# First transfers on one queue, cond and bias as rows, and row 0's second half behind the last down product

### Which function is being tuned?

```python
x = x + L0(x)    # x @ W_base.T + b_base + 2 * sum_e cond[b,e] * (x @ As[e].T) @ Bs[e].T   (8 experts, rank 16)
x = x + L1(x)    # softmax(cond), the top 2 of 8 experts, weights w; mlp = (gelu(x@gate) * (x@up)) @ down, I = 512
                 # sum_k w_k * mlp(x, expert k)  +  mlp(x, shared)
x = x + L2(x)    # x @ (sum_g cond[b,g] * weight[g] * mask).T + bias
x = x + L3(x)    # the same with weights of its own
```

### What does the change do?

At the start, x of row 0 is the first transfer of the SP queue, followed by lora_b (in pieces of 256 bytes, 256 of them, where 512 pieces of 128 bytes were) and W_base, which was on the ACT queue. `cond` and the bias of layer 0 come as one row each on one partition; TensorE spreads `cond` over the partitions and turns the bias into a column. lora_b is transposed on VectorE in blocks of 32x32 where TensorE did it, and lora_a is brought into the same order by a matmul with a permuted identity. The top-2 indices are found after `w0_eff` of row 0.

At the end, the down products of the steps 21 and 22 go in halves into the banks of the last product, so that `x2_part` is formed two steps earlier. The output product of row 0's second half goes behind the last down product. ScalarE and GpSimd finish row 0's first half and VectorE the second; the outputs are stored from both queues.

```diff
         def _(sp):
             x_v = x.rearrange("b (p n) d -> b p n d", n=NT)
-            sp.dma_start(b_nat[:], lora_b.rearrange("e (q l) r -> q e (l r)", l=BL)).then_inc(lora_b_in, 16)
             sp.dma_start(x_nat[:, 0], x_v[0]).then_inc(x_in[0], 16)
+            sp.dma_start(b_nat[:].rearrange("p e h r -> p e (h r)"),
+                         lora_b.rearrange("(e0 e2) (ol oh) r -> (e2 ol) e0 (oh r)", e0=E0, oh=OH)).then_inc(lora_b_in, 16)
+            sp.dma_start(wbase_sb[:], w_base).then_inc(wbase_in, 16)
             sp.dma_start(w_raw[:, 0, 0], shared_gate).then_inc(w_in[0][0], 16)
...
         def _(act):
-            act.dma_start(cond_row[:].rearrange("p b e -> p (b e)"),
-                          cond.rearrange("b e -> (b e)").partition_broadcast(P)).then_inc(condrow_in, 16)
             act.dma_start(a_sb[:], lora_a.rearrange("e r c -> (e r) c")).then_inc(lora_a_in, 16)
-            act.dma_start(wbase_sb[:], w_base).then_inc(wbase_in, 16)
-            act.dma_start(bias0[:], b_base.rearrange("(p a) -> p a", a=1)).then_inc(bias0_in, 16)
+            act.dma_start(cond_nat[:], cond.rearrange("(a b) e -> a (b e)", a=1)).then_inc(cond_in, 16)
+            act.dma_start(bias0_row[:], b_base.rearrange("(a p) -> a p", a=1)).then_inc(bias0_in, 16)
...
+            cond_all = cond_ps.rearrange("p (b e) -> p b e", b=B)
+            dve.wait_ge(cond_ps_ready, 1)
+            dve.wait_ge(select_step, 2)
+            nc.vector.tensor_tensor(cond_own[:], cond_all, own_group[:].to_broadcast([P, B, E]), ALU.mult) \
                 .then_inc(select_step, 1)
+            nc.vector.tensor_copy(cond_row[:], cond_all).then_inc(cond_row_ready, 1)
+            dve.wait_ge(select_step, 3)
+            nc.vector.reduce_sum(lora_scale[:], cond_own[:], AX_X).then_inc(select_step, 1)
...
+            dve.wait_ge(lora_b_in, 16)
+            nc.vector.transpose(bT[:].rearrange("p (l h) -> p h l", h=OH),
+                                b_nat[:].rearrange("p e h r -> p h e r")).then_inc(bT_ready, 1)
+            dve.wait_ge(a_ps_ready, 1)
+            dve.wait_ge(select_step, 4)
+            nc.vector.tensor_scalar(a_w[:, 0], a_ps[:, 0:P], lora_scale[:, 0:1], None, ALU.mult).then_inc(a_w0_ready, 1)
...
+            dve.wait_ge(bias0_ps_ready, 1)
+            nc.vector.tensor_copy(bias0[:], bias0_ps).then_inc(bias0_ready, 1)
+            layer0_weight(0)
             dve.wait_ge(topk_step, B)
             nc.vector.tensor_tensor(top_dif[:], top_val[:, :, 1:2], top_val[:, :, 0:1], ALU.subtract) \
                 .then_inc(topk_step, 1)
...
-            dve.wait_ge(bias23_ready, 1)
-            output(0, 0)
-
-            dve.wait_ge(down_done, LAST)
-            dve.wait_ge(x1_ready, 2)
-            nc.vector.tensor_tensor(x2_part[:], acc_ps[1][:], x1[:, 1], ALU.add).then_inc(x2_part_ready, 1)
+                if s == LAST - 1:
+
+                    dve.wait_ge(down_done, SUMMED + 1)
+                    dve.wait_ge(x1_ready, 2)
+                    nc.vector.tensor_tensor(x2_part[:], acc_ps[1][:], x1[:, 1], ALU.add).then_inc(x2_part_ready, 1)
...
+            dve.wait_ge(bias23_ready, 1)
+            output(0, 1)
             for half in TAIL_ORDER:
                 output(1, half)
...
             keep_busy(BUSY_AT_START)
+            pe.wait_ge(order_ready, 1)
+            pe.wait_ge(lora_a_in, 16)
+            mm(a_ps[:, 0:P], order[:], a_sb[:], start=True, stop=True).then_inc(a_ps_ready, 1)
+
+            pe.wait_ge(ones_ready, 1)
+            pe.wait_ge(cond_in, 16)
+            mm(cond_ps, ones_row[:], cond_nat[:], start=True, stop=True).then_inc(cond_ps_ready, 1)
+            keep_busy(4 * P)
...
             transpose_x(0, range(0, NT // 2))
             transpose_x(0, range(NT // 2, NT))
+
+            pe.wait_ge(bias0_in, 16)
+            pe.wait_ge(cond_row_ready, 1)
+            mm(bias0_ps, bias0_row[:], ones_row[:, 0:1], start=True, stop=True).then_inc(bias0_ps_ready, 1)
             layer0_base(0)
             layer0_lora(0)
...
+            def down_apart(s):
+
+                b, k = UNITS[s // NC]
+                ws, c, i = weight_set(b, k), s % NC, s % H_SLOTS
+                cols = slice(c * P, (c + 1) * P)
+                pe.wait_ge(w_lo_ready, 3 * ws + 3)
+                pe.wait_ge(h_hi_ready, s + 1)
+                if s == SUMMED + 1:
+
+                    pe.wait_ge(gelu_done, STEPS - 1)
+                    pe.wait_ge(h_lo_ready, s + 1)
+                for half in TAIL_ORDER:
+                    mm(last_ps[half][:, 0:T // 2], w_hi[:, ws, 2, cols], h_hi[:, i, HALVES[half]],
+                       start=s == SUMMED + 1, stop=False)
+                for half in TAIL_ORDER:
+                    mm(last_ps[half][:, 0:T // 2], w_lo[:, ws, 2, cols], h_hi[:, i, HALVES[half]], start=False, stop=False)
+                pe.wait_ge(h_lo_ready, s + 1)
+                for half in TAIL_ORDER:
+                    last = mm(last_ps[half][:, 0:T // 2], w_hi[:, ws, 2, cols], h_lo[:, i, HALVES[half]],
+                              start=False, stop=False)
+                last.then_inc(down_done, 1)
...
-                if s == OUT0_AT + 2:
+                if s - LAG == LAST:
+                    down_last()
+
                     pe.wait_ge(bias23_ready, 1)
                     output(0, 1)
-                if s - LAG == LAST:
-                    down_last()
+                elif s - LAG > SUMMED:
+                    down_apart(s - LAG)
                 else:
                     down(s - LAG)
```

More of the change, by code:

```diff
@@ L58, in cond_resid_kernel @@
     NSETS = 1 + 2 * B
-    BL = 2
-    Q = P // BL
+    E0 = 2
+    E2 = E // E0
+    OH = 4
+    OL = P // OH
+    assert E0 * R == 32 and OL == 32
     def weight_set(b, k):
@@ L75, in cond_resid_kernel @@
         ident = sb("ident", [P, P])
+        order = sb("order", [P, P])
         tiny = sb("tiny", [P, 2])
@@ L81, in cond_resid_kernel @@
         a_sb = sb("a_sb", [P, D])
-        b_nat = sb("b_nat", [Q, E, BL * R])
+        b_nat = sb("b_nat", [P, E0, OH, R])
         wbase_sb = sb("wbase_sb", [P, D])
-        b_lr = sb("b_lr", [Q, BL, E, R])
         bT = sb("bT", [P, P])
@@ L88, in cond_resid_kernel @@
         cond_own = sb("cond_own", [P, B, E])
-        cond_col = sb("cond_col", [P, B])
         lora_scale = sb("lora_scale", [P, B])
@@ L93, in cond_resid_kernel @@
         w0_lo = sb("w0_lo", [P, P], F32R)
+        bias0_row = sb("bias0_row", [1, P])
         bias0 = sb("bias0", [P, 1])
+        cond_nat = sb("cond_nat", [1, B * E])
+        ones_row = sb("ones_row", [1, P])
         cond_row = sb("cond_row", [P, B, E])
@@ L138, in cond_resid_kernel @@
         busy_ps = acc_ps[1]
-        bT_ps = misc_ps
         xT_ps = [[gate_ps[0], gate_ps[1]], [acc_ps[1], acc_ps[1]]]
+        a_ps = up_ps[1]
+        cond_ps = misc_ps[:, 0:B * E]
+        bias0_ps = misc_ps[:, B * E:B * E + 1]
         w0_ps = [up_ps[0], misc_ps]
@@ L150, in cond_resid_kernel @@
         x_in = [sem(f"x_in{b}") for b in range(B)]
-        condrow_in = sem("condrow_in")
+        cond_in = sem("cond_in")
         lora_a_in = sem("lora_a_in")
@@ L155, in cond_resid_kernel @@
         bias0_in = sem("bias0_in")
+        bias0_ps_ready = sem("bias0_ps_ready")
+        bias0_ready = sem("bias0_ready")
         w_in = [[sem(f"w_in{s}_{m}") for m in range(3)] for s in range(NSETS)]
@@ L164, in cond_resid_kernel @@
         ident_ready = sem("ident_ready")
+        ones_ready = sem("ones_ready")
+        cond_ps_ready = sem("cond_ps_ready")
+        cond_row_ready = sem("cond_row_ready")
+        order_ready = sem("order_ready")
+        a_ps_ready = sem("a_ps_ready")
         xT_ps_ready = sem("xT_ps_ready")
         xT_ready = sem("xT_ready")
-        b_lr_ready = sem("b_lr_ready")
-        bT_ps_ready = sem("bT_ps_ready")
         bT_ready = sem("bT_ready")
@@ L208, in cond_resid_kernel @@
         out_raw_ready = sem("out_raw_ready")
-        out01_ready = sem("out01_ready")
-        out01_done = sem("out01_done")
+        out00_ready = sem("out00_ready")
+        act_out_done = sem("act_out_done")
         SPLIT_AT = {1 + 3 * n + m: (ws, m) for n, ws in enumerate(range(1, NSETS)) for m in range(3)}
@@ L219, in cond_resid_kernel @@
         LAST = STEPS - 1
+        SUMMED = LAST - 3
         def x1_columns(b, half):
@@ L229, in cond_resid_kernel @@
         HALVES = [slice(0, T // 2), slice(T // 2, T)]
-        BUSY_AT_START = 35 * P
+        BUSY_AT_START = 18 * P
         block = ctx.enter_context(nc.Block())
@@ L268, in _ @@
             first, second = slice(0, NT // 2), slice(NT // 2, NT)
-            sp.wait_ge(out_ready, 1)
+            sp.wait_ge(out00_ready, 1)
             sp.dma_start(out_v[0][:, first], out_sb[:, 0, first]).then_inc(out_done, 16)
@@ L272, in _ @@
             sp.dma_start(out_v[1][:, second], out_sb[:, 1, second]).then_inc(out_done, 16)
-            sp.wait_ge(out_ready, 3)
-            sp.dma_start(out_v[1][:, first], out_sb[:, 1, first]).then_inc(out_done, 16)
```

(96 more changed lines are left out.)

### What did one profiled run look like?

The page is one execution under the profiler, slowest core; times in us unless marked ns, Lnnn a source line. Parts: engine busy times, 40 slices in busy tenths (PEclk is TensorE's granted clock), DMA queues, the critical chain, the costliest instruction groups (busy, mean ns, idle before and its releaser), DMA issues.

```text
span 65.6 us, 1111 instructions
## 1 busy us (share of the span) xinstructions
PE 61.3 (93%) x309; PEld 51.0 (78%) x309; DVE 48.5 (74%) x97; ACT 37.6 (57%) x73; POOL 25.5 (39%) x28
## 2 busy tenths in 40 slices
PE   5989989999999999999999999999999999999830
PEld 5978768788888888888888888888888888888520
DVE  0163396787698686499999979979899945949650
ACT  0374336699987983997778664446644665060200
POOL 4010179378758577867655940000007000000400
PEclk9999999999999999999999999999999999999999
DMA  0798999999999300000000000000000000000224
GB/s 0 98 230 235 368 336 354 329 300 290 304 342 330 94 2 0 5 5 0 0 0 0 0 0 0 0 10 0 0 0 0 0 0 0 0 0 0 80 97 142
DMA packets 8708, 6.48 MB, mean 99 GB/s; under 512 B 1408, under 2 KB 7168, under 8 KB 8704
## 3 DMA queue, kind: packets, MB, share of 16 engines
q1 hardware_dynamic: 7984, 6.16, 32.1%
q10 hardware_dynamic: 720, 0.27, 1.8%
HBM read 5.91 MB, written 0.52 MB: 98 GB/s over the span
## 4 chain that ended last, share of the span: by engine, by line
PE 80%; DMA 8%; DVE 4%; ACTq 2%; issue 1%; ACT 1%; DVEq 0%
PE up_ps L642 9%; PE up_ps L648 8%; PE gate_ps L645 8%; PE up_ps L645 8%; DMA bias<-in_L_cond_b_base 8%; PE acc_ps L661 8%; PE acc_ps L658 8%; PE acc_ps L659 8%; PE gate_ps L642 8%; PE gate_ps L648 8%; DVE w_hi L443 1%; DVE out_sb L516 1%; PE up_ps L684 1%; ACTq L334 1%; ACT x_hi L357 1%
## 5 line engine op out<-in xcount | busy, mean ns | idle before, releaser
L288 POOL TENSOR_TENSOR w_lo<-w_raw,w_hi 128x512 fp32r<-128x512 f32 x15 | 19.4, 1294 | 11.0 <-ACT w_hi L350 7.8
L377 ACT ACTIVATE gelu_g<-gate_ps 128x512 f32<-128x512 f32 x24 | 14.3, 600 | 15.1 <-PE gate_ps L648 14.4
L510 DVE TENSOR_TENSOR h_lo<-up_ps,h_hi 128x512 fp32r<-128x512 f32 x23 | 15.7, 682 | 0.2
L502 DVE SCALAR_TENSOR_TENSOR up_ps<-up_ps,route_w,gelu_g 128x512 f32<-128x512 f32 x15 | 11.4, 758 | 5.5 <-PE up_ps L648 5.2
L370 ACT ACTIVATE h_hi<-up_ps 128x512 fp32r<-128x512 f32 x23 | 13.7, 595 | 0.6 <-DVE up_ps L500 0.6
L642 PE MATMUL up_ps<-x_hi,w_hi 128*128 128x512 f32 x24 | 9.3, 394 | 0.3 <-DVE w_hi L443 0.3
L658 PE MATMUL acc_ps<-h_hi,w_hi 128*128 128x512 f32 x23 | 9.4, 409 | 0.0
L648 PE MATMUL up_ps<-x_lo,w_hi 128*128 128x512 f32 x24 | 9.2, 390 | 0.0
L645 PE MATMUL gate_ps<-x_hi,w_lo 128*128 128x512 f32 x24 | 9.2, 390 | 0.0
L645 PE MATMUL up_ps<-x_hi,w_lo 128*128 128x512 f32 x24 | 9.2, 389 | 0.0
L661 PE MATMUL acc_ps<-h_lo,w_hi 128*128 128x512 f32 x23 | 9.0, 391 | 0.0
(11 more groups left out here) (104 smaller groups left out, 77.1 us busy)
## 6 DMA issues: line engine op xcount, KB each, us to landing
w_raw<-in_L_cond_skill_gate SPq DMA_DIRECT2D x4, 256.0 KB, 4.3
w_raw<-in_L_cond_skill_up SPq DMA_DIRECT2D x4, 256.0 KB, 4.8
w_raw<-in_L_cond_skill_down SPq DMA_DIRECT2D x4, 256.0 KB, 5.1
gw<-in_L_cond_weight SPq DMA_DIRECT2D x2, 512.0 KB, 6.3
x_nat<-in_x SPq DMA_DIRECT2D x2, 256.0 KB, 4.7
out<-out_sb SPq DMA_DIRECT2D x3, 128.0 KB, 1.7
w_raw<-in_L_cond_shared_gate SPq DMA_DIRECT2D x1, 256.0 KB, 5.2
w_raw<-in_L_cond_shared_up SPq DMA_DIRECT2D x1, 256.0 KB, 5.5
```

The lines of the kernel that those rows point to most:

```text
L288: nc.gpsimd.tensor_tensor(w_lo[:, ws, m], w_raw[:, ws, m], w_hi[:, ws, m].bitcast(F32), ALU.subtract).then_inc(w_lo_ready, 1)
L377: nc.scalar.activation(gelu_g[:, s % GELUS], gate_ps[s % GATES][:], ACT.Gelu_apprx_tanh) \
L502: nc.vector.scalar_tensor_tensor(up[:], up[:], route_w[:, b, k - 1:k], gelu_g[:, s % GELUS], ALU.mult, ALU.mult).then_inc(h_ready, 1)
L510: nc.vector.tensor_tensor(h_lo[:, s % H_SLOTS], up_ps[s % UPS][:], h_hi[:, s % H_SLOTS].bitcast(F32), ALU.subtract).then_inc(h_lo_ready, 1)
```

### How fast was the old version?

| what | value |
|---|---|
| time, median of three executions | 67.13 us |
| the profiled execution: its own time, and its span | 67.37 us, 65.6 us |
| busy share of the span: PE, PEld, DVE, ACT, POOL | 93%, 78%, 74%, 57%, 39% |
| the chain that ended last, by engine | PE 80%, DMA 8%, DVE 4%, ACTq 2% |
| DMA packets, and of these under 512 B | 8708, 1408 |
| granted TensorE clock | full in all 40 slices |

### What was predicted before the run?

The prediction took the head up to the first up product and the tail behind the last down products to set the end, with waits almost wholly through TensorE. Sum: 67.13 - 0.6 - 0.45 = 66.1 us, 65.4 to 66.8 in 8 of 10 cases.

### Did it help?

The edit cost 4.0% of the run time.

| | before | after |
|---|---|---|
| time, median of four executions | 67.06 us | 70.05 us (69.32 to 70.61) |
| ratio to before, 95% interval | | 1.0395 [1.0335, 1.0455] |
| profiled execution: time, span | 67.37, 65.6 us | 70.29, 68.3 us |
| first up product starts (timeline) | 9.53 us | 12.64 us |
| last addition ends (timeline) | 63.41 us | 66.07 us |

The kernel became slower by 3.0 us; 66.1 us was predicted, with 65.4 to 66.8 us as the range. The ratio is formed from the fast executions alone, without the slowest of each kernel (68.79 and 70.61 us), so it is not the quotient of the two medians.

The account below looks back on a forecast made before the run.

Parts of the forecast that it names:

- The wait for the bias: Head: with the bias landing earlier, x_hi could begin near 7.05 us instead of 7.58; counted as 0.45 us.
- Earlier transfers: Head: fewer transfer pieces let x and the gate weights land earlier, though the gate transfer is fourth on its queue; 0.15 us.
- The head: Stretch up to the first up product, at 9.53 us before: that product comes 0.6 us earlier, between 0.2 and 1.0.
- The late fetch of the experts: Head: the new selection issues the expert fetch later; taken as inside its slack.
- The end: Tail: row 0's second half, moved behind the last down product, runs while VectorE forms x2T, so 0.45 us go.
- The way to a slower kernel: Gate and up weights about 1 us later, late fetch stalling ScalarE: head loses 1.5 us, 68.2 us; over 2% slower: 0.05.

### Why was the prediction wrong?

The main cause is a line of the change for which the prediction had no term: the filler at the start, matmuls of ones whose result nobody reads, was cut from 35 matmuls to 18. The prediction put this at nothing, without a reason, and it cost more than all the rest. With the short filler, TensorE works at the lower of its two levels until about 12 us, and the way through the small products that lead to the first step takes 1.7 times as long: from the first of them to the first product with the up weights (the first up product) 8.80 us pass, against 5.19 with the filler restored. With the filler back at 35 and everything else as changed, the kernel took 67.86 us instead of 70.05 (ratio to before 1.0098 instead of 1.0395); with the filler cut to 18 in the kernel before and nothing else, 68.87 us instead of 67.20.

The levels are read from durations. In the changed kernel with 35 filler matmuls, these, 128 columns each, took 3.84 us, or 1.17 columns per ns: the level of 1.2 GHz. Matmuls of 512 columns in the steps follow each other at 0.23 us, or 2.2 per ns: that of 2.4 GHz. The transposes of x took 1.06 us after 18 filler matmuls and 0.97 us of idle time, and 0.61 us in the same kernel after 35 without a gap. The Trainium skill says in "TensorE: Matmul & The Clock Gate", Part 1, that TensorE's default is the throttled state and activity releases it. These traces agree in part: a filler matmul at the start took 0.110 us, and in the steps a column took half the time. But after the 18, TensorE was busy for 8.16 of the 8.20 us from 3.80 us on and stayed at the lower level until about 12 us. There the measurement decides; why the level rose so late is not shown.

The line of the kernel before on which the first point below rests (x_hi is the high part of layer 0's output, and the end of the line says what ScalarE waited for):

```profile
7.58 0.47 ACT L357 ACTIVATE x_hi<-up_ps,bias 128x256 fp32r<-128x256 f32 x1 [1.29 <-DMA bias<-in_L_cond_b_base]
```

Point by point:

- *The wait for the bias is worth 0.45 us.* This step failed twice. First, the size: the prediction took it that x_hi could begin 0.40 us after the issue of its product, x times `w0_eff`. Before the change it began 0.93 us after that issue (6.65 us), with the bias as its last wait. In the four traces in which the bias was there in time and this product ran at the upper level, x_hi began 0.79 or 0.80 us after it (with the filler restored at 8.14 us, after 7.34). So the wait was worth some 0.13 us, an estimate from these rows (0.93 - 0.80). Second, the wait did go out of the chain, but the bias is added to a product that needs `w0_eff`, and that came later: at 8.24 us in the changed kernel, at 6.99 us with the filler restored, at 6.30 us before. In the kernel before, `cond` came to VectorE by transfer at 3.42 us; now it passes through a product on TensorE and arrives at 5.18 us (5.26 with the filler restored). The prediction named the added products and the longer VectorE series, but put no price on them.
- *Earlier transfers are worth 0.15 us.* They do come earlier: the shared gate weights, issued at 2.18 us, landed 4.2 us later, where it had been 5.2 us after 2.17. But the cast of these weights began at 8.80 us, behind `w0_eff` (for which VectorE waited 1.00 us on the small products) and the search for the top-2 indices that the change put behind it. What was saved turned into waiting.
- *The head, the stretch up to the first up product, is worth 0.6 us.* This step failed. With 35 filler matmuls too no gain is to be seen: the first up product came at 9.66 and 9.34 us in the two traces of the new start, at 9.53, 9.42 and 9.33 us in the three of the old one. In the last two of these `w0_eff` came 0.4 to 0.5 us later than in the kernel before and the first up product still sooner: the cast of the up weights just ahead of it took 0.42 us instead of 0.91. There x_hi came later too, at 7.95 and 7.84 us instead of 7.58; so the wait for the bias was not what set the first up product.
- *The late fetch of the experts lies inside its slack.* It held. The first fetch went out at 9.84 us instead of 5.97, and TensorE's list of waits in the changed kernel has no transfer but lora_a's 1.0 us.
- *The end, with row 0's second output product behind the last down product, is worth 0.45 us.* In the trace of the changed kernel it is: 0.45 us less from the first up product to the last addition, and the halved down products cost nearly as much as whole ones (1.52 us from their first to the last down product, 1.46 before up to the output product). In the time it did not show: the end alone on the old start gave 1.0016 [0.9986, 1.0046], a gain of 0.1 us at most. In that run's profile and in a second one with the last store on the other queue, the stretch up to the last addition was some 0.4 us shorter, but the last store's issue took 0.65 and 1.14 us instead of 0.37.
- *The way to a slower kernel* was seen in late weights and a stalled ScalarE, at 68.2 us. It came by TensorE's speed instead.

What remains is about 1% that the new start costs with the full filler: the start alone with 35 filler matmuls took 1.0135 [1.0085, 1.0185] of the time before. Part lies outside the span: in all executions of kernels with the old start the time is 1.73 to 1.83 us above the span, in those with the new start and 35 filler matmuls 1.77 to 2.15 us. The rest can't be read from the traces, since both profiled executions with the new start and 35 filler matmuls were the shortest of their kernels (67.55 us each). It stays open.

### What carries over to other kernels?

Before work on a start is priced, look whether TensorE runs at its higher level there: compare the duration of one small matmul at the start with its like later on. A filler whose result nobody reads was worth some 2 us here, and shortening it belongs in the sum like any other term. A wait that ends last is worth only the distance to the input that would end next, here some 0.13 us for the bias, and taking it out gives nothing if that other input now comes later; follow each input of the first large product to its own source.

### What did the runs show of the hardware that was not expected?

The profile's granted clock doesn't show the two levels here. For the kernel after, busy time in stretches (from and to, length, then the busy us and instructions of PE, PEld, DVE, ACT and POOL, the granted clock, the transfers' share, GB/s):

```profile
2.90:3.80 0.90, 0.00 (x0) 0.00 (x0) 0.00 (x0) 0.62 (x2) 0.00 (x0) 1.00 0.73 166
3.80:12.00 8.20, 8.16 (x36) 7.10 (x37) 3.50 (x19) 2.63 (x7) 1.77 (x2) 1.00 0.49 159
```

The clock reads 1.00 throughout, and TensorE counts as busy for 8.16 of 8.20 us, while the small products there take about twice as long as the same ones with the filler at 35: in the chain of waits the four transposes of x stand for 0.85 us against 0.44. A busy share near 100% at a granted clock of 1.00 was about half speed.

The level also doesn't rise at the same point each time. With the same start and the same 35 filler matmuls, the transposes of x took 0.66 us in the kernel before and 1.11 us in the run with the end of the change alone:

```profile
4.76 0.44 PE L616 MATMUL misc_ps<-ident,b_lr 64*128 64x64 f32 x2
5.14 1.11 PE L582 MATMUL gate_ps<-ident,x_nat 128*128 128x128 f32 x4
6.05 0.50 PE L587 MATMUL up_ps<-ident,wbase_sb 128*128 128x128 f32 x2
6.38 0.39 PE L592 MATMUL up_ps<-bT,a_w 128*128 128x128 f32 x2
```

The rise fell behind the transposes there. With the new start it fell inside the filler once: the 35 matmuls took 3.52 us in the run with the start alone and 3.84 us with the whole change and the filler restored. The Trainium skill says in "TensorE: Matmul & The Clock Gate", Part 1, that the point varies from run to run; these traces agree.
